# The last v convolution into a score bank, and exponentials that wait for one bank

## The chip, the cores and the metric

The program runs on all 8 cores of one Trainium2 chip, each on one image of a batch of 8. The cores exchange nothing. The metric is the device time of the slowest core. The kernel before takes 136.68 us (median of 3 runs, 136.53 to 136.82).

## The reference

Each core holds one image x of 64 rows, 128 columns and 32 channels (H, W, C). Biases are added to every convolution and have their own inputs.

```
x = x + attention(group_norm(x))        # group_norm: 32 groups of one channel over H and W
x = x + scan(group_norm(x))

attention(X): q, k, v = three 3x3 convolutions of X, dilation 2, SAME, 32 channels each, plus bias
              for every row h: softmax over columns of (q[h] @ k[h].T), times v[h]
scan(X):      h = 0; for the columns w from the last to the first:
                  h = relu(conv1d over the 64 rows, 5 taps, of (X[:, w] + h) + b); out[:, w] = h
```

## The kernel before, in words

The work has three stages. The first loads x and computes the statistics of the first group norm. The second is attention over 8 groups of 8 image rows (NG = 8, groups 0 to 7). The third is the scan over 128 columns, in 8 chunks of 16, and it can start only when the second group norm, which needs every group's result, has given its scale and shift.

Every fp32 product is replaced by products of a high fp16 part and a low fp16 part. So each value that TensorE (PE) multiplies exists twice, and the low parts are made by VectorE (DVE) or GpSimd (POOL) as "full minus high".

One group g of attention goes through these steps, and each engine has its own hand-written order of them:

- PE `conv_qk(g)`: 9 matmuls of 512 columns; ScalarE (ACT) evacuates twice (`evac_qk`), DVE copies the high part, POOL makes the low part `qkl`, and DMAs move the parts to other partitions (`k_moved`, `ql_moved`, `kl_moved`; for groups 0, 1 and 7 POOL issues the last of these itself, L372).
- PE `scores(g)`: 8 matmuls of 128 columns into the two banks of ps_s; DVE `row_max(g)` (L832) takes the row maxima of both banks in one instruction.
- PE `shifted_scores(g)`: the products again with all parts, 16 matmuls, and then 8 that add the negated maxima (L1038, L1044, L1049), into two banks: those of ps_t, for group 6 ps_qk and ps_t[0], for group 7 ps_t[1] and ps_qk (`shifted_bank`). ACT takes the exponential twice, in fp32 (pt) and fp16 (ph); for groups 5, 6 and 7 bank by bank (L552, L553), signalled by exp_half after the first bank and exp_done after the second. The low part pl = pt - ph is DVE's for groups 0 to 4, and for group 5 DVE's second bank (L838) and POOL's first (L403); for groups 6 and 7 it is POOL's, bank by bank.
- PE `conv_v(g)`: 36 matmuls of 64 columns into ps_v (L952); ACT evacuates the high part (`evac_v`, L510), DVE makes the low part (`lo_v`, L805). ps_v is one bank, so `conv_v(g)` waits until `lo_v(g - 1)` has read it (v_done).
- PE `values(g)`: 24 matmuls of 33 columns into ps_o (L952 too, as both call the helper `products`); DVE normalises (`normed`: a reciprocal at L797 and a product at L799). PE `to_rows(g)` transposes the result into ps_x (L1080). DVE `residual(g)` (L791) adds it to x in place, and `stats2(g)` (L811) takes the statistics of the result. `values(g)` needs the product of `normed(g - 1)`, as both use ps_o.

After group 7, DVE aggregates: `first_parts` has already reduced the statistics of the first groups to one mean and variance (L647 to L651: a bn_aggr and three small instructions), `last_parts` (L657) copies those of the remaining groups as they are, PE's `gather` (L958) spreads them over the partitions, and DVE's second bn_aggr (L664) reads one row of them. For one group norm this row holds 4 times 15 numbers (4 partition groups; 3 numbers from `first_parts` and 6 for each of 2 remaining groups). Then come a dozen short instructions up to `affine`, and the scan.

In the scan PE and DVE hand each column to each other (L1193, L909, L918); nothing of it is touched by the change.

The two last calls of the group loop on PE, groups 6 and 7, do nothing; their work stands behind the loop, written out call by call. DVE's order for the last groups is written out in the same way.

## Time and profile before

| what | value |
|---|---|
| median of 3 runs | 136.68 us (136.53 to 136.82) |
| the profiled execution | 136.59 us |
| its span on the slowest core, core 3 | 134.7 us (other cores 133.0 to 134.5) |
| mean granted TensorE clock | 0.732 on core 3, 0.727 to 0.739 over the cores |
| PE, DVE, ACT, POOL busy | 88%, 73%, 67%, 31% of the span |
| chain that ended last (page, section 4), shares of the span | PE 64%, DVE 12%, ACT 12%, issue 6%, DMA 3% |
| attention's end | last reciprocal of DVE at 61.88 us |
| second group norm | 61.88 us to the first state of the scan at 68.00 us |
| scan | 68.00 us to the end |

The profiled execution's own time is 1.9 us longer than its longest span; that much lies outside the instructions. A busy share is an average over the three stages. The granted clock is 1.0 in attention and 0.5 in the scan, so its mean says where it fell, not how high it was in a stage. The page cuts the span into 40 slices of 3.37 us; PEclk there reads 9 up to slice 18, 7 in slice 19 and 5 from then on.

Times in the rows are microseconds from the span's start on core 3 unless another core is named. PE's matmuls are pipelined: the start of one operation's first matmul to the start of the next operation's is the time it takes from PE, and the lengths overlap.

### The profile page before, as it was taken

To read this page: it belongs to the slowest core of one execution; us is meant where nothing else is said; L and a number is where in the kernel's file an instruction comes from. 1 tells how busy PE (TensorE), PEld (TensorE's weight loads), DVE (VectorE), ACT (ScalarE), POOL (GpSimd) and SP (SyncE) were. 2 spreads that over 40 slices of the span, in tenths; PEclk is the share of its full clock that TensorE was granted. 3 is DMA by queue.
4 is the path that set the end of the run, shared out by engine and by line. 5 is a ranking of instruction groups with operands and counts; after the bars stand their busy time and mean duration, and the time that the engine had idled before them with its cause. 6 is when DMAs were issued, how large, how long until landed. Compare 5 with 4: busy or idle time off the path is not lost.

```text
span 134.7 us, 4580 instructions; the slowest of 8 cores (133.0 to 134.7 us)
## 1 busy us (share of the span) xinstructions
PE 118.3 (88%) x1850; PEld 82.7 (61%) x1850; DVE 98.4 (73%) x406; ACT 90.3 (67%) x171; POOL 42.3 (31%) x79
## 2 busy tenths in 40 slices
PE   3998799999999999875288889798999999999991
PEld 1343355575766858663176667686777868677661
DVE  6867836778998898989665666667777777777772
ACT  4006898899998859783199979796967859442000
POOL 6910448407803206772061131313112221300200
PEclk9999999999999999997555555555555555555555
DMA  3999401211111111100000001010101010010101
GB/s 105 217 252 321 170 20 54 73 39 32 37 51 35 36 52 39 34 0 5 0 0 2 5 0 45 0 45 0 40 5 45 5 40 0 5 40 5 40 0 40
DMA packets 5544, 6.51 MB, mean 48 GB/s; under 512 B 1138, under 2 KB 3892, under 8 KB 5524
## 3 DMA queue, kind: packets, MB, share of 16 engines
q1 hardware_dynamic: 5332, 6.04, 15.4%
q8 instruction: 14, 0.23, 0.7%
q0 software_dynamic: 192, 0.20, 0.5%
q14 instruction: 6, 0.05, 0.1%
HBM read 3.57 MB, written 1.08 MB: 35 GB/s over the span
## 4 chain that ended last, share of the span: by engine, by line
PE 64%; DVE 12%; ACT 12%; issue 6%; DMA 3%; POOL 1%; SPq 0%; ACTq 0%; DVEq 0%; POOLq 0%
PE ps_s L1193 7%; PE ps_t L1193 7%; PE ps_s L964 6%; PE ps_qk L984 5%; PE ps_v L1193 5%; PE ps_o L1193 4%; PE ps_qk L1193 4%; PE ps_v L952 4%; PE ps_x L1193 4%; DMA qq<-qkl 3%; PE ps_o L952 2%; PE ps_s L1146 2%; PE ps_t L1049 2%; DVE gr_hi L909 2%; PE ps_t L1146 2%
## 5 line engine op out<-in xcount | busy, mean ns | idle before, releaser
L368 POOL TENSOR_TENSOR qkl<-qk,qq 128x512 f16<-128x512 f32 x8 | 9.2, 1156 | 21.4 <-ACT qk L502 13.1
L964 PE MATMUL ps_s<-xl 128*128 128x512 f16 x34 | 10.7, 481 | 2.1 <-DVE xl L692 2.1
L599 ACT ACTIVATE res<-xo,wtb 64x128 f32<-64x128 f32 x16 | 8.2, 510 | 5.7 <-POOL og L436 5.5
L832 DVE TENSOR_REDUCE nmax<-ps_s 128x8 bf16<-128x1024 f32 x8 | 9.7, 1214 | 0.7 <-PE ps_s L1009 0.7
L569 ACT ACTIVATE xlh<-xo,affine 64x128 f16<-64x128 f32 x15 | 9.1, 604 | 1.4 <-DVE affine L688 1.1
L515 ACT ACTIVATE gst<-gst,eps 128x1 f32<-128x1 f32 x2 | 0.6, 295 | 12.9 <-DVE gst L664 12.9
L436 POOL TENSOR_TENSOR og<-og,res 128x264 f32<-128x264 f32 x7 | 5.2, 740 | 12.6 <-ACT og L610 12.5
L964 PEld LDWEIGHTS ps_s<-xl 128*128 128x128 f16 x34 | 4.0, 123 | 7.5 <-issue 3.8
L783 DVE TENSOR_TENSOR xl<-xn,xh 128x512 f16<-128x512 f32 x8 | 6.4, 796 | 3.0 <-ACT xh L491 2.6
L426 POOL TENSOR_TENSOR xrl<-xr,xrh 128x128 f16<-128x128 f32 x7 | 2.9, 420 | 17.8 <-ACT xr L569 17.8
L569 ACT ACTIVATE xl<-xo,affine 64x128 f32<-64x128 f32 x14 | 8.4, 601 | 0.2
L952 PE MATMUL ps_v<-wh,xh 128*128 128x64 f16 x96 | 8.1, 193 | 0.4 <-DVE vl L805 0.2
L838 DVE TENSOR_TENSOR pl<-pt,ph 128x1024 f16<-128x1024 f32 (+1 forms) x6 | 7.8, 1307 | 0.6 <-ACT ph L549 0.4
L952 PE MATMUL ps_v<-wlo,xh 128*128 128x64 f16 x96 | 8.0, 193 | 0.0
L952 PE MATMUL ps_v<-wh,xl 128*128 128x64 f16 x96 | 8.0, 193 | 0.0
L501 ACT ACTIVATE kk<-ps_qk,bqk,scales 128x512 f16<-128x512 f32 x7 | 5.5, 781 | 3.3 <-PE ps_qk L984 2.9
L429 POOL TENSOR_TENSOR xll<-xl,xlh 128x136 f16<-128x136 f32 x7 | 3.1, 441 | 14.4 <-ACT xl L569 14.4
L403 POOL TENSOR_TENSOR pl<-pt,ph 128x512 f16<-128x512 f32 x5 | 5.8, 1161 | 1.7 <-ACT ph L553 1.7
L952 PE MATMUL ps_o<-vh,ph 128*128 128x33 f16 x64 | 5.8, 179 | 0.5 <-DVE pl L838 0.5
L984 PE MATMUL ps_qk<-xh,wh 128*128 128x512 f16 x21 | 5.7, 380 | 0.6 <-ACT xh L479 0.6
L548 ACT ACTIVATE pt<-ps_t,s_scale 128x1024 f32<-128x1024 f32 x5 | 5.6, 1126 | 0.5 <-PE ps_t L1049 0.5
L952 PEld LDWEIGHTS ps_v<-wh,xh 128*128 128x128 f16 x96 | 5.1, 98 | 1.4 <-DVE vl L805 0.7
(294 smaller groups left out, 443.8 us busy)
## 6 DMA issues: line engine op xcount, KB each, us to landing
raw<-x_taps SPq DMA_DIRECT2D x8, 256.0 KB, 7.8
out<-og SPq DMA_DIRECT2D x8, 132.0 KB, 1.8
xo<-x_rows SPq DMA_DIRECT2D x3, 256.0 KB, 4.0
kk<-kk SPq DMA_DIRECT2D x16, 32.0 KB, 1.9
qq<-qkl SPq DMA_DIRECT2D x16, 32.0 KB, 1.9
kl<-qkl SPq DMA_DIRECT2D x10, 32.0 KB, 1.9
wtb<-w_conv SPq DMA_DIRECT2D x1, 289.0 KB, 6.2
xo<-x_rows SPq DMA_DIRECT2D x2, 128.0 KB, 5.3
```

Of the source, the lines that this page charges most:

```text
L368: nc.gpsimd.tensor_tensor(qkl[s][:], qk[s % 2][:], qq[s][:], ALU.subtract).then_inc(qkl_done, 1)
L403: nc.gpsimd.tensor_tensor(pl[s][:, j], pt[s][:, j], ph[s][:, j], ALU.subtract).then_inc(pl_pool, 1)
L548: nc.scalar.activation(pt[s2][:], ps_t[:], ACT.Exp, scale=s_scale[:])
L569: return nc.scalar.activation(to, columns(frm, chunk, odd), ACT.Identity, bias=bi2[frm, 0:1], scale=sc2[frm, 0:1])
L599: nc.scalar.activation(late[to, :, t0:t0 + COLS], columns(frm, chunk, 1), ACT.Identity, bias=bv[frm])
L783: nc.vector.tensor_tensor(xl[s][:, :, DIL:DIL + W], xn[:, s % 2], xh[s][:, :, DIL:DIL + W], ALU.subtract).then_inc(lo_done, 1)
L832: nc.vector.tensor_reduce(nmax[s][:], ps_s[:], AX_X, ALU.max, negate=True).then_inc(max_done, 1)
L838: nc.vector.tensor_tensor(pl[s][:, halves], pt[s][:, halves], ph[s][:, halves], ALU.subtract).then_inc(pl_done, 1)
L952: last = nc.tensor.matmul(out_ap, lhsT, rhs, start=(n == 0), stop=(n == len(pairs) - 1))
L964: nc.tensor.matmul(ps_s[:, 0].rearrange("p t w -> p (t w)"), xl[3][:, 0, 0:P], xl[3][:, :, 0:W], start=True, stop=True)
L984: last = nc.tensor.matmul(conv_bank(g), w_[:, d, for_qk], x_[s][:, :, DIL * d:DIL * d + W], start=(w_ is wh and x_ is xh and d == 0), stop ...
L1193: mm = nc.tensor.matmul(acc(n), w_[:, d, :], state[:, d:d + width], start=False, stop=last and d == 1, skip_group_check=True)
```

## The change

It touches the end of attention only, from group 5 on.

- PE: `conv_v(6)` goes from behind `scores(6)` to behind `scores(7)`; `to_rows(4)` goes ahead of `scores(7)`; `shifted_scores(7)` goes ahead of `values(5)`.
- `conv_v(7)` writes ps_s[1], the second score bank, instead of ps_v (`value_bank`), and waits for the last `row_max` (max_done) instead of `lo_v(6)` (v_done). ACT and DVE read it there.
- For groups 6 and 7 PE signals shifted_half once the first bank has its maxima, and ACT's exponentials of that bank wait for this instead of for both banks.
- ACT: `evac_v(6)` goes behind the exponentials of group 6 instead of those of group 5.
- Group 5's low parts: DVE takes the first bank (waiting for exp_half) and POOL the second (waiting for exp_done).
- DVE: `lo_v(6)` goes behind `residual(4)` and `stats2(4)`; `first_parts` goes directly behind it and covers 5 groups instead of 6, so `last_parts` copies 3 groups instead of 2 and the row that is gathered grows from 60 to 84 numbers; `lo_v(7)` goes ahead of `normed(6)`.

```diff
@@ -125,7 +125,7 @@
         identb = sb("identb", [P, P], BF16)
         same = sb("same", [P, R, C])
         own = sb("own", [P, R])
-        parts = [sb("parts0", [P, R, 15]), sb("parts1", [P, R, 15])]
+        parts = [sb("parts0", [P, R, 15]), sb("parts1", [P, R, 21])]
 
         signs = sb("signs", [P, 3])
         base = [sb("base0", [P, 4]), sb("base1", [P, 2])]
...
@@ -186,6 +185,11 @@
             return ps_t[:, j]
 
 
+        def value_bank(g):
+            bank = ps_s[:, 1].rearrange("p t w -> p (t w)") if g == NG - 1 else ps_v[:]
+            return bank[:, 0:2 * TP * C]
+
+
         def width_of(n):
             return LCOLS if n % 2 == 0 else COLS
 
...
@@ -409,7 +413,7 @@
                     split_scan_weights()
 
             over_groups(pool, step)
-            lo_exp(NG - 3, 1, 0)
+            lo_exp(NG - 3, 1, 1)
             lo_exp(NG - 2, 0, 0)
             lo_exp(NG - 2, 0, 1)
             lo_exp(NG - 1, 1, 0)
...
@@ -507,7 +511,8 @@
 
                 if not isinstance(g, int) or g >= 2:
                     act.wait_ge(pv_mm, g - 1)
-                nc.scalar.activation(vh[s][:, :, 0:C], ps_vv, ACT.Copy, scale=V_SCALE).then_inc(vh_done, 1)
+                nc.scalar.activation(vh[s][:, :, 0:C], value_bank(g).rearrange("p (r f) -> p r f", f=C), ACT.Copy,
+                                     scale=V_SCALE).then_inc(vh_done, 1)
 
 
             def root(which):
...
@@ -543,12 +548,15 @@
                     hi(3, 3)
                     evac_v(1, 1)
 
-                act.wait_ge(shifted, g + 1)
+                if g < NG - 2:
+                    act.wait_ge(shifted, g + 1)
                 if g < NG - 3:
                     nc.scalar.activation(pt[s2][:], ps_t[:], ACT.Exp, scale=s_scale[:])
                     nc.scalar.activation(ph[s2][:], ps_t[:], ACT.Exp, scale=s_scale[:]).then_inc(exp_done, 1)
                 else:
                     for j, done in enumerate((exp_half, exp_done)):
+                        if g >= NG - 2:
+                            act.wait_ge(shifted if j else shifted_half, g + 1 if j else g - (NG - 3))
                         nc.scalar.activation(pt[s2][:, j], shifted_bank(g, j), ACT.Exp, scale=s_scale[:])
                         nc.scalar.activation(ph[s2][:, j], shifted_bank(g, j), ACT.Exp, scale=s_scale[:]).then_inc(done, 1)
                 if g == 0:
...
@@ -557,10 +565,10 @@
                     hi(g + 4, s)
                 if exists(g + 5):
                     normalise(g + 5, (s + 5) % 4, quarter + (s + 5) // 4)
-                if g and g < NG - 2:
+                if g and g < NG - 3:
                     evac_v(g + 1, 1 - s2)
-                if g == NG - 1:
-                    evac_v(g, 1)
+                if g >= NG - 2:
+                    evac_v(g, s2)
 
             over_groups(act, step)
 
...
@@ -802,8 +810,8 @@
 
             def lo_v(g, s):
                 dve.wait_ge(vh_done, g + 1)
-                nc.vector.scalar_tensor_tensor(vl[s][:, :, 0:C], ps_vv, V_SCALE, vh[s][:, :, 0:C],
-                                               ALU.mult, ALU.subtract).then_inc(v_done, 1)
+                nc.vector.scalar_tensor_tensor(vl[s][:, :, 0:C], value_bank(g).rearrange("p (r f) -> p r f", f=C), V_SCALE,
+                                               vh[s][:, :, 0:C], ALU.mult, ALU.subtract).then_inc(v_done, 1)
 
 
             def stats2(g):
...
@@ -834,7 +842,10 @@
 
             def lo_exp(g, s, halves=slice(0, 2)):
 
-                dve.wait_ge(exp_done, g + 1)
+                if g == NG - 3:
+                    dve.wait_ge(exp_half, 1)
+                else:
+                    dve.wait_ge(exp_done, g + 1)
                 nc.vector.tensor_tensor(pl[s][:, halves], pt[s][:, halves], ph[s][:, halves], ALU.subtract).then_inc(pl_done, 1)
 
             lo_v(0, 0)
...
@@ -866,18 +877,18 @@
             over_groups(dve, step)
             row_max(NG - 2, 0)
             normed(NG - 4, 0)
-            lo_exp(NG - 3, 1, slice(1, 2))
+            lo_exp(NG - 3, 1, slice(0, 1))
             row_max(NG - 1, 1)
-            lo_v(NG - 2, 0)
             residual(NG - 4, 0)
             stats2(NG - 4)
+            lo_v(NG - 2, 0)
+            dve.wait_ge(bn2, NG - 3)
+            first_parts(1, bst[:, 0:NG - 3, :])
             normed(NG - 3, 1)
             residual(NG - 3, 1)
             stats2(NG - 3)
+            lo_v(NG - 1, 1)
             normed(NG - 2, 0)
-            lo_v(NG - 1, 1)
-            dve.wait_ge(bn2, NG - 2)
-            first_parts(1, bst[:, 0:NG - 2, :])
             residual(NG - 2, 0)
             dve.wait_ge(pv_mm, NG)
             nc.vector.reciprocal(rs[1][:], ps_ov[:, :, C]).then_inc(recip, 1)
...
@@ -896,7 +907,7 @@
             stats2(NG - 1)
 
             dve.wait_ge(bn2, NG)
-            last_parts(1, bst[:, NG - 2:NG, :])
+            last_parts(1, bst[:, NG - 3:NG, :])
             gathered(1)
             corrected(1, gn2_ok)
 
...
@@ -989,12 +1000,14 @@
             def conv_v(g, s):
                 if g == 0:
                     pe.wait_ge(split_ok, 2)
-                if not isinstance(g, int) or g >= 1:
+                if g == NG - 1:
+                    pe.wait_ge(max_done, NG)
+                elif not isinstance(g, int) or g >= 1:
                     pe.wait_ge(v_done, g)
                 for tp in range(TP):
                     pairs = [(x_[s][:, tp, DIL * d:DIL * d + W], w_[:, d, for_v])
                              for w_, x_ in ((wh, xh), (wlo, xh), (wh, xl)) for d in range(KW)]
-                    last = products(ps_v[:, 64 * tp:64 * tp + 64], pairs)
+                    last = products(value_bank(g)[:, 64 * tp:64 * tp + 64], pairs)
                 last.then_inc(v_mm, 1)
 
 
...
@@ -1048,6 +1060,8 @@
                     for tp in range(TP):
                         last = nc.tensor.matmul(shifted_bank(g, j)[:, tp, :], nmax[s % 2][:, j, tp:tp + 1].to_broadcast([P, P]), identb[:],
                                                 start=False, stop=(tp == TP - 1), skip_group_check=True)
+                    if j == 0 and g >= NG - 2:
+                        last.then_inc(shifted_half, 1)
                 last.then_inc(shifted, 1)
 
 
...
@@ -1113,16 +1127,18 @@
                 shifted_scores(g, s, quarter)
                 if g == NG - 3:
                     scores(g + 1, (s + 1) % 4, (g + 1) // 4)
-                conv_v(g + 1, (s + 1) % 4)
+                else:
+                    conv_v(g + 1, (s + 1) % 4)
                 if not isinstance(g, int) or g >= 1:
                     values(g - 1, 1 - s2)
 
             over_groups(pe, step)
             shifted_scores(NG - 2, (NG - 2) % 4, (NG - 2) // 4)
+            to_rows(NG - 4, 0)
             scores(NG - 1, (NG - 1) % 4, (NG - 1) // 4)
-            to_rows(NG - 4, 0)
+            conv_v(NG - 2, (NG - 2) % 4)
+            shifted_scores(NG - 1, (NG - 1) % 4, (NG - 1) // 4)
             values(NG - 3, 1)
-            shifted_scores(NG - 1, (NG - 1) % 4, (NG - 1) // 4)
             conv_v(NG - 1, (NG - 1) % 4)
             to_rows(NG - 3, 1)
             values(NG - 2, 0)
```

The first place is PE after the maxima of group 6 have been added. Buffer numbers stand behind the names: on0 is group 4's normalised result, kk3 and qq3 belong to group 7, vh1 and ph1 to group 5, xh2 to group 6. Before:

```order
L1009 MATMUL ps_s<-kk3,qq3 128x128 [waits max_done,k_moved3]
L1009 MATMUL ps_s<-kk3,qq3 128x128 x7
L1080 MATMUL ps_x<-ident,on0 128x128 [waits resid,norm_done]
L1080 MATMUL ps_x<-ident,on0 128x128
L952 MATMUL ps_o<-vh1,ph1 128x33 [waits v_done,norm_done,pl_pool,pl_done]
L952 MATMUL ps_o<-vl1,ph1 128x33
```

And now:

```order
L1094 MATMUL ps_x<-ident,on0 128x128 [waits resid,norm_done]
L1094 MATMUL ps_x<-ident,on0 128x128
L1022 MATMUL ps_s<-kk3,qq3 128x128 [waits max_done,k_moved3]
L1022 MATMUL ps_s<-kk3,qq3 128x128 x7
L963 MATMUL ps_v<-wh,xh2 128x64 [waits v_done]
L963 MATMUL ps_v<-wh,xh2 128x64 x2
```

The transposes of group 4 and the scores of group 7 have changed places, and `conv_v(6)` stands where `values(5)` stood.

The second place is PE at the end of `shifted_scores(7)`. Before:

```order
L1049 MATMUL ps_t<-identb,nmax1 128x128 [waits max_done]
L1049 MATMUL ps_t<-identb,nmax1 128x128 x3
L1049 MATMUL ps_qk<-identb,nmax1 128x128 x4
L952 MATMUL ps_v<-wh,xh3 128x64 [waits v_done]
L952 MATMUL ps_v<-wh,xh3 128x64 x2
```

And now:

```order
L1061 MATMUL ps_t<-identb,nmax1 128x128 [waits max_done]
L1061 MATMUL ps_t<-identb,nmax1 128x128 x3
L1061 MATMUL ps_qk<-identb,nmax1 128x128 x4
L963 MATMUL ps_o<-vh1,ph1 128x33 [waits v_done,norm_done,pl_pool,pl_done]
L963 MATMUL ps_o<-vl1,ph1 128x33
```

`values(5)` has come between the shifted scores of group 7 and `conv_v(7)`, which follows it.

The third place is DVE from the normalisation of group 5 (rs1, on1) to that of group 6 (rs0, on0); vl1 is group 7's. Before:

```order
L797 RECIPROCAL rs1<-ps_o 128x8 [waits pv_mm]
L799 TENSOR_TENSOR on1<-ps_o,rs1 128x256 [waits recip]
L791 SCALAR_TENSOR_TENSOR xo<-ps_x,unscale_v,xo 128x256 [waits t_mm]
L811 BN_STATS bst<-xo 128x6 [waits resid]
L797 RECIPROCAL rs0<-ps_o 128x8 [waits pv_mm]
L799 TENSOR_TENSOR on0<-ps_o,rs0 128x256 [waits recip]
L805 SCALAR_TENSOR_TENSOR vl1<-ps_v,vh1 128x8x32 [waits vh_done]
L647 BN_AGGR first<-bst 128x2 [waits bn2]
L649 TENSOR_SCALAR parts1<-own,first 128x4 [waits chain]
```

And now, from the bn_aggr on:

```order
L655 BN_AGGR first<-bst 128x2 [waits bn2]
L657 TENSOR_SCALAR parts1<-own,first 128x4 [waits chain]
L658 TENSOR_SCALAR parts1<-own,first 128x4
L659 TENSOR_SCALAR parts1<-own 128x4
L805 RECIPROCAL rs1<-ps_o 128x8 [waits pv_mm]
L807 TENSOR_TENSOR on1<-ps_o,rs1 128x256 [waits recip]
L799 SCALAR_TENSOR_TENSOR xo<-ps_x,unscale_v,xo 128x256 [waits t_mm]
L819 BN_STATS bst<-xo 128x6 [waits resid]
L813 SCALAR_TENSOR_TENSOR vl1<-ps_s,vh1 128x8x32 [waits vh_done]
L805 RECIPROCAL rs0<-ps_o 128x8 [waits pv_mm]
L807 TENSOR_TENSOR on0<-ps_o,rs0 128x256 [waits recip]
```

The bn_aggr and its three small instructions have left the place behind the normalisation of group 6 and stand ahead of that of group 5, and group 7's `lo_v` has gone from behind the normalisation of group 6 to ahead of it.

## Rows read from the trace of the kernel before

**Rows 1.** Timeline, PE: start, length, engine, line, out<-in, count, idle before.

```profile
53.09 0.23 PE L1038 MATMUL ps_qk<-qq,kk 64*128 64x128 f16 x1
...
54.30 0.40 PE L1009 MATMUL ps_s<-kk,qq 32*128 32x128 f16 x8
54.63 0.44 PE L1080 MATMUL ps_x<-ident,on 128*128 128x128 f32 x2
55.58 0.19 PE L952 MATMUL ps_o<-vh,ph 128*128 128x33 f16 x1 [0.51 <-DVE pl L838]
...
56.28 0.23 PE L1038 MATMUL ps_t<-qq,kk 64*128 64x128 f16 x1
...
57.39 0.25 PE L952 MATMUL ps_v<-wh,xh 128*128 128x64 f16 x3
...
58.46 0.44 PE L1080 MATMUL ps_x<-ident,on 128*128 128x128 f32 x2
58.73 0.18 PE L952 MATMUL ps_o<-vh,ph 128*128 128x33 f16 x1
...
60.50 0.44 PE L1080 MATMUL ps_x<-ident,on 128*128 128x128 f32 x2 [1.00 <-DVE on L799]
60.88 0.19 PE L952 MATMUL ps_o<-vh,ph 128*128 128x33 f16 x1
```

**Rows 2.** Timeline, ACT, end of attention.

```profile
51.76 0.68 ACT L553 ACTIVATE ph<-ps_t,s_scale 128x512 f16<-128x512 f32 x1
...
57.65 0.69 ACT L552 ACTIVATE pt<-ps_t,s_scale 128x512 f32<-128x512 f32 x1 [0.76 <-PE ps_qk L1049]
...
59.95 0.41 ACT L510 ACTIVATE vh<-ps_v 128x256 f16<-128x256 f32 x1
```

**Rows 3.** Timeline, DVE, end of attention.

```profile
51.56 1.21 DVE L832 TENSOR_REDUCE nmax<-ps_s 128x8 bf16<-128x1024 f32 x1
...
53.78 1.74 DVE L838 TENSOR_TENSOR pl<-pt,ph 128x512 f16<-128x512 f32 x1
55.45 1.21 DVE L832 TENSOR_REDUCE nmax<-ps_s 128x8 bf16<-128x1024 f32 x1
...
58.94 0.48 DVE L791 SCALAR_TENSOR_TENSOR xo<-ps_x,unscale_v,xo 128x256 f32<-128x256 f32 x1 [0.53 <-PE ps_x L1080]
...
59.80 0.19 DVE L797 RECIPROCAL rs<-ps_o 128x8 f32<-128x8 f32 x1
...
60.39 0.43 DVE L805 SCALAR_TENSOR_TENSOR vl<-ps_v,vh 128x256 f16<-128x256 f32 x1
60.73 0.31 DVE L647 BATCH_NORM_AGGREGATE first<-bst 128x2 f32<-128x36 f32 x1
...
61.46 0.47 DVE L791 SCALAR_TENSOR_TENSOR xo<-ps_x,unscale_v,xo 128x256 f32<-128x256 f32 x1
61.88 0.21 DVE L883 RECIPROCAL rs<-ps_o 128x8 f32<-128x8 f32 x1
```

**Rows 4.** Timeline, POOL, end of attention.

```profile
52.73 1.04 POOL L372 DMA_DIRECT2D kl<-qkl  x2 [0.29 <-POOL qkl L368]
53.79 1.18 POOL L403 TENSOR_TENSOR pl<-pt,ph 128x512 f16<-128x512 f32 x1
...
59.00 2.32 POOL L403 TENSOR_TENSOR pl<-pt,ph 128x512 f16<-128x512 f32 x2 [0.88 <-ACT ph L553]
```

**Rows 5.** DMA issues: size of one, median time to landing.

```profile
kl<-qkl POOLq DMA_DIRECT2D x6, 32.0 KB, 1.8
```

**Rows 6.** Windows, core 0: PE, PEld, DVE, ACT, POOL busy, PEclk, DMA share, GB/s.

```profile
61.00:62.00 1.00, 0.28 (x4) 0.27 (x2) 0.96 (x5) 0.07 (x1) 0.00 (x0) 0.52 0.00 0
```

**Rows 7.** Timeline, DVE of core 0: its last reciprocal of attention.

```profile
61.08 0.21 DVE L883 RECIPROCAL rs<-ps_o 128x8 f32<-128x8 f32 x1
```

**Rows 8.** Timeline, PE and DVE, the second group norm.

```profile
64.57 0.65 PE L958 MATMUL ps_x<-parts,same 128*128 128x60 f32 x2 [1.35 <-DVE parts L657]
...
65.26 0.43 DVE L664 BATCH_NORM_AGGREGATE gst<-ps_x 128x2 f32<-128x60 f32 x1 [0.84 <-PE ps_x L958]
```

More of the change, by code:

```diff
@@ L169, in build @@
         ps_ov = ps_o[:, 0:GROWS * (C + 1)].rearrange("p (r f) -> p r f", f=C + 1)
-        ps_vv = ps_v[:, 0:2 * TP * C].rearrange("p (r f) -> p r f", f=C)
         bv = bias[:, 1:2]
@@ L233, in build @@
         qq_done = sem("qq_done"); k_moved = [sem(f"k_moved{s}") for s in range(4)]; ql_moved = [sem(f"ql_moved{s}") for s in range(4)]; kl_moved = [sem(f"kl_moved{s}") for s in range(4)]; kl_by_pool = [sem(f"kl_by_pool{i}") for i in range(len(BY_POOL))]
-        v_done = sem("v_done"); s_mm = sem("s_mm"); max_done = sem("max_done"); shifted = sem("shifted")
+        v_done = sem("v_done"); s_mm = sem("s_mm"); max_done = sem("max_done"); shifted = sem("shifted"); shifted_half = sem("shifted_half")
         exp_done = sem("exp_done"); exp_half = sem("exp_half"); pl_done = sem("pl_done"); pl_pool = sem("pl_pool"); norm_first = sem("norm_first"); t_first = sem("t_first"); resid_first = sem("resid_first"); vh_done = sem("vh_done"); pv_mm = sem("pv_mm"); recip = sem("recip"); norm_done = sem("norm_done")
```

## The prediction

> **What bounds the kernel now.** I read the views in this order. First the page's chain of waits: PE has 64% of it, DVE and ACT 12% each, DMA 3% (the table above has its line). That is an average over three stages, and the change lies in one of them, so it only says that transfers bound little. Then the timelines of the four engines over the end of attention, 51 to 62 us, next to each other. The reader is to look in them for the starts that carry a wait in brackets. PE has two such waits there: 0.51 us for DVE's low part ahead of `values(5)` at 55.58, and 1.00 us for DVE's product ahead of `to_rows(6)` at 60.50 [rows 1]. ACT waits 0.76 us ahead of group 7's exponentials at 57.65 [rows 2]. The end of the stage is DVE's last reciprocal at 61.88, which waits for `values(7)` [rows 3]; all that follows hangs on it. Going back from there: `values(7)` starts at 60.88, just after `lo_v(7)` (60.39 + 0.43); this follows the normalisation of group 6 from 59.80, which follows `residual(5)` at 58.94, which waits for `to_rows(5)`, which PE starts at 58.46, right behind `conv_v(7)` at 57.39 and `shifted_scores(7)` at 56.28 [rows 1, 3]. So the last stretch is PE up to 58.46 and then a chain that goes to DVE and back. The question is when `to_rows(5)` starts after the change, and how long the chain is from there.
>
> **The change on PE, step by step.** Up to 51.4 us nothing differs. `conv_v(6)` leaves, `values(4)` moves up, and then `shifted_scores(6)` can start as soon as the first bank of group 5's exponentials is free: 51.76 + 0.68 = 52.44, with 0.06 for the signal 52.50, instead of 53.09 [rows 1, 2]. Spacings, start to start: a block of shifted scores takes 1.11 (56.28 to 57.39) when matmuls over all rows of the array follow, and 1.21 (53.09 to 54.30) when the short ones of scores follow, so I charge 0.10 for each such changeover; scores 0.33 (54.30 to 54.63); `to_rows` 0.27 (58.46 to 58.73); `conv_v` 1.07 (57.39 to 58.46); `values` 0.70 with the changeover behind it (55.58 to 56.28), so 0.60 without [all rows 1]. Then:
> `to_rows(4)` 52.50 + 1.11 = 53.61; `scores(7)` + 0.27 + 0.10 = 53.98; `conv_v(6)` + 0.33 = 54.31; `shifted_scores(7)` + 1.07 + 0.10 = 55.48, which is 0.80 earlier than 56.28; `values(5)` + 1.11 = 56.59; `conv_v(7)` + 0.60 = 57.19; `to_rows(5)` + 1.07 = 58.26, which is 0.20 earlier than 58.46.
> So of the 0.80 us of lead, 0.60 is paid back at once, because `values(5)` now stands between `shifted_scores(7)` and `conv_v(7)`.
>
> **What has to be ready for that.** Group 7's maxima: its scores end about 54.4, so `row_max(7)` runs from there for 1.21 to 55.6, against 55.45 to 56.66 before [rows 3]; the maxima are added from 55.48 + 0.66 = 56.1 (the last 0.45 of the block), so they are in time. This holds only if DVE's half of group 5's low part is out of the way, which takes 1.74 us before [rows 3]. Its row beside POOL's explains this: both start within 0.01 us (53.78, 53.79), POOL takes its usual 1.18, to 54.97, and DVE ends at 55.52, 0.55 after that [rows 3, 4]. So DVE stood still until POOL was done, and its own work is about 0.6. After the change, DVE waits for the first bank only. It comes free of `row_max(6)` at 52.77 (51.56 + 1.21), normalises group 4 (0.59, by 59.80 to 60.39) and starts about 53.3, half a microsecond ahead of POOL, whose turn comes at 53.79 behind its DMAs. I take 0.6, to 53.9; the bounds are 0.55 and 1.74.
> The Trainium skill, "SBUF — State Buffer", section "SBUF: two separate sides", says that the port pair the two engines share is an exclusive lock, which goes to whichever starts first, and that the other blocks for the whole instruction. The row of 1.74 us agrees. The same section warns that descriptors of a DMA issued by GpSimd can wait for that pair, and POOL issues its two transfers of `kl` from 52.73 to 53.77 [rows 4], across DVE's new place. By the rows alone, the second is issued at about 53.25 and lands 1.8 us later [rows 5], at 55.05, while PE needs it at 55.48 + 0.33 = 55.81; by the rule it could be up to 0.6 later, 55.7, which still is in time. The sum is the same either way.
> ACT: the exponentials of group 6 lose `evac_v(6)` ahead of them and the wait for the second bank, and those of group 7 can start about 56.5 instead of 57.65. Four take 57.65 to 59.95 = 2.30 [rows 2], so `evac_v(7)` runs 58.8 to 59.2, and POOL's last low part ends about 1 us before 61.32 (59.00 + 2.32) [rows 4]. Both are off the path: this is what shifted_half brings, and I count it as nothing except where `values(7)` waited for POOL, below. Were the cover gone, it would be worth at most the 0.76 us that ACT waited.
>
> **The chain behind `to_rows(5)`.** `residual(5)` starts 0.48 later (58.46 to 58.94): 58.74. It and `stats2(5)` take 0.86 (58.94 to 59.80): 59.60. Now `lo_v(7)` comes first, 0.34 (60.39 to 60.73): 59.94. Then normalisation to `to_rows(6)`, 0.70 (59.80 to 60.50): 60.64. `values(7)` + 0.27 = 60.91, since its low part is ready. Before, it was 60.88: the order costs back what was left, since `to_rows(6)` now waits for `lo_v(7)` as well. But the second half of `values(7)` waited for POOL's 61.32, and 61.88 is 0.56 after that, of which 0.06 is the signal; so the block of 24 is 0.30 + 0.50 = 0.80, and the last reciprocal comes at 61.71, 0.17 earlier than 61.88 [rows 1, 3, 4]. `first_parts` (60.73 to 61.46 = 0.73) ran ahead of `residual(6)` and ends just before 61.88 with it; it goes to a place ahead of `normed(5)`. There DVE is done at about 57.5 (`row_max(7)` to 55.6, then 0.86 + 0.34 + 0.73), and the product of group 5 is ready at 58.1, 0.15 ahead of `to_rows(5)`. So it is hidden, but with that little to spare.
>
> **The longer gathered row.** This lies on the path, behind the last reciprocal. A bn_aggr of 36 numbers takes 0.31, of 60 0.43 [rows 3, 8], so 84 take 0.55: +0.12. The gathering matmul takes 0.65 for 60 columns [rows 8]; 24 more cost between 0 and 0.26 (all of it in proportion), and I take 0.07, nearer to the lower end, because most of a small matmul's length is fixed in the rows (33 columns 0.18, 128 columns 0.22 to 0.23 [rows 1]). `last_parts` copies 24 more numbers per partition: 0.02. Together +0.21, between +0.12 and +0.40.
>
> **Sum.** -0.17 + 0.21 = +0.04 us. Own time of the profiled execution 136.59, so 136.63; it was 0.09 under the median of 136.68, which gives 136.72. I forecast **136.7 us**, no change that can be measured. A measurement of this kernel can tell about 0.2%, 0.27 us. With the width between its bounds and 0.15 on the PE spacings the forecast's own range is 136.4 to 137.1.
>
> **Rivals.**
> A, slower: TensorE's clock falls earlier. It goes from 2.4 to 1.2 GHz at this point of every core. On core 0 the granted clock of 61 to 62 us is 0.52 [rows 6], so it fell at about 61.04, just ahead of that core's last reciprocal at 61.08 [rows 7], with PE thinly used around its wait of 1.00 us [rows 1]. Core 0 is 0.8 us ahead of core 3 there. After the change this wait grows: `values(6)` ends its issue at 58.26 + 0.27 + 0.60 = 59.13 and PE next works at 60.64, 1.51 against (60.50 - 59.33) 1.17. If the fall comes ahead of `values(7)`, its 24 matmuls issue at half the speed: 0.60 more, 0.3 if it falls in the middle. Time 136.7 + 0.3 to 0.6: 137.2. It decides when a fall lies before about 61.4 on core 3's scale on the slowest core. Against it: the work between is the same, and a core whose clock falls early need not be the slowest. Chance 0.2.
> B, faster: the lead of the shifted scores comes through. If `to_rows(5)` and the normalisation of group 6 were not held by `values(5)` and `lo_v(7)`, the last reciprocal would keep its distance of 5.60 from 56.28 (61.88 - 56.28) and come 0.80 earlier; -0.80 + 0.21 = -0.59, 136.1. For it: PE's wait of 1.00 us shows slack in the order. Against it: DVE's product is what PE waits for, and it moved by little. Chance 0.15, with partial forms of it.
> C, slower: the lock falls the other way. If DVE's subtraction starts after 53.79, it ends at 55.5 as before, `row_max(7)` ends at 56.66, the maxima are added from 56.72, and `values(5)` starts 0.45 later, 57.17 instead of 56.59: +0.58, 137.3. It needs DVE half a microsecond later than worked out. Chance 0.1.
>
> **Numbers.** Forecast 0.55, of which 0.03 faster, 0.47 same, 0.05 slower; A 0.2 (0.04 same, 0.16 slower); B 0.15 (0.14 faster, 0.01 same); C 0.1, slower. Faster 0.17, same 0.52, slower 0.31. The range reaches to B's and over C's: 136.1 to 137.4.
>
> **What would show it.** Right: `shifted_scores(7)` starts about 55.5 and `values(5)` directly behind it; DVE's half of group 5 takes about 0.6; no wait of PE is left ahead of `values(5)`; PE waits over 1.2 us ahead of `to_rows(6)`; the last reciprocal is within 0.2 us of 61.7, counted from the same start; the second bn_aggr takes 0.55. Wrong: a last reciprocal before 61.4, a DVE half of 1.7 us, a clock at half speed ahead of `values(7)`, or a bn_aggr no longer than 0.45.

## The result and the profile after

The changed kernel takes 137.25 us (median of 5 runs, 137.11 to 137.77) against 136.68 us for the kernel before, run beside it (5 runs). The ratio is 1.0042, with a 95% interval of 1.0025 to 1.0059: slower by 0.57 us, more than a measurement of this kernel leaves open. The profiled execution took 137.11 us. Medians here and below are over all executions, while the ratios and intervals leave out the few in which a whole execution ran slowed (one of e4's, one of e6's and one of before's), so a ratio is not the quotient of two medians.

The page of the changed kernel shows its span (here of core 4), the busy time of the engines, the granted clock over 40 slices of 3.38 us, and the chain that ended last:

```profile
span 135.2 us, 4580 instructions; the slowest of 8 cores (133.6 to 135.2 us)
...
PE 118.0 (87%) x1850; PEld 83.1 (61%) x1850; DVE 98.1 (73%) x406; ACT 90.2 (67%) x171; POOL 42.3 (31%) x79
...
PEclk9999999999999999995555555555555555555555
...
PE 62%; ACT 14%; DVE 11%; issue 6%; DMA 4%; SPq 1%; DVEq 0%; ACTq 0%
```

PEclk reads 9 for 18 slices and 5 from the 19th on, where the page of before has a 7 in slice 19: on the slowest core the clock falls earlier. The busy times hardly differ; the loss is in waits.

The slowest core is 4 now and was 3 before, and cores start attention at slightly different times. So I put all of them on one scale: the last `row_max` but one (of group 6), which no edit touches, starts at 51.56 on core 3 of before [rows 3] and at 50.80 on core 4 of after. To times of after below, 0.76 us is added for comparison; "on the old scale" means that, and for other cores and kernels the same start is used.

DVE's timeline after (start, length, engine, line, out<-in, count, idle before it and what ended this):

```profile
50.80 1.21 DVE L840 TENSOR_REDUCE nmax<-ps_s 128x8 bf16<-128x1024 f32 x1
...
52.49 0.68 DVE L849 TENSOR_TENSOR pl<-pt,ph 128x512 f16<-128x512 f32 x1
53.65 1.22 DVE L840 TENSOR_REDUCE nmax<-ps_s 128x8 bf16<-128x1024 f32 x1 [0.48 <-PE ps_s L1022]
...
57.92 0.48 DVE L799 SCALAR_TENSOR_TENSOR xo<-ps_x,unscale_v,xo 128x256 f32<-128x256 f32 x1 [0.54 <-PE ps_x L1094]
...
59.34 0.43 DVE L813 SCALAR_TENSOR_TENSOR vl<-ps_s,vh 128x256 f16<-128x256 f32 x1 [0.47 <-ACT vh L514]
59.68 0.20 DVE L805 RECIPROCAL rs<-ps_o 128x8 f32<-128x8 f32 x1
...
61.80 0.21 DVE L894 RECIPROCAL rs<-ps_o 128x8 f32<-128x8 f32 x1 [0.20 <-PE ps_o L963]
...
65.26 0.54 DVE L672 BATCH_NORM_AGGREGATE gst<-ps_x 128x2 f32<-128x84 f32 x1 [0.88 <-PE ps_x L969]
```

In this order they are: maxima of group 6; low part of group 5; maxima of group 7; `residual(5)`; `lo_v(7)`; reciprocal of group 6; the last reciprocal; the second bn_aggr. The answer to DVE's 1.74 us [rows 3] is 0.68 us, and it starts at 53.25 on the old scale. The new thing is the wait in brackets: 0.47 us ahead of `lo_v(7)`, for ACT. The last reciprocal stands at 62.56 on the old scale, against 61.88. The bn_aggr has gone from 0.43 to 0.54.

ACT's timeline after: `evac_v(6)`, the first exponential of group 7, `evac_v(7)`:

```profile
55.23 0.40 ACT L514 ACTIVATE vh<-ps_v 128x256 f16<-128x256 f32 x1
56.61 0.69 ACT L560 ACTIVATE pt<-ps_t,s_scale 128x512 f32<-128x512 f32 x1 [0.98 <-PE ps_o L963]
...
58.91 0.40 ACT L514 ACTIVATE vh<-ps_s 128x256 f16<-128x256 f32 x1
```

The exponentials of group 7 were released by ps_o, that is by `values`, 0.98 us after ACT had become free. PE's timeline after, which answers to [rows 1]:

```profile
51.78 0.21 PE L1050 MATMUL ps_qk<-qq,kk 64*128 64x128 f16 x1 [0.42 <-issue]
...
52.90 0.39 PE L1094 MATMUL ps_x<-ident,on 128*128 128x128 f32 x2
53.22 0.40 PE L1022 MATMUL ps_s<-kk,qq 32*128 32x128 f16 x8
53.54 0.26 PE L963 MATMUL ps_v<-wh,xh 128*128 128x64 f16 x3
...
54.70 0.23 PE L1050 MATMUL ps_t<-qq,kk 64*128 64x128 f16 x1
...
55.81 0.18 PE L963 MATMUL ps_o<-vh,ph 128*128 128x33 f16 x1
...
56.42 0.25 PE L963 MATMUL ps_s<-wh,xh 128*128 128x64 f16 x3
...
57.47 0.41 PE L1094 MATMUL ps_x<-ident,on 128*128 128x128 f32 x2
...
60.39 0.69 PE L1094 MATMUL ps_x<-ident,on 128*128 128x128 f32 x2 [1.91 <-DVE on L807]
60.88 0.23 PE L963 MATMUL ps_o<-vh,ph 128*128 128x33 f16 x1
...
64.52 0.69 PE L969 MATMUL ps_x<-parts,same 128*128 128x84 f32 x2 [1.38 <-DVE parts L665]
```

These are `shifted_scores(6)`, `to_rows(4)`, `scores(7)`, `conv_v(6)`, `shifted_scores(7)`, `values(5)`, `conv_v(7)`, `to_rows(5)`, `to_rows(6)`, `values(7)` and the gather. PE waits for no other engine from 51.78 to `values(6)`, and then it waits 1.91 us ahead of `to_rows(6)`, where it waited 1.00 us before.

The scan itself is not slower: from its first state to the end of the span the eight cores take 66.5 to 67.2 us after and 66.6 to 67.3 before. The first state comes at 68.38 to 68.86 on the old scale, against 67.60 to 68.00 before, so the whole loss lies ahead of the scan.

### The profile page after: what moved, and what is told of

It reads as the page before. It is cut to its first block, busy times and chain, and to the rows that moved or that the text cites. A ratio compares the mean times of both kernels' runs of the same rounds, so it can differ in the third digit from the quotient of the medians.

```text
span 135.2 us, 4580 instructions; the slowest of 8 cores (133.6 to 135.2 us)
## 1 busy us (share of the span) xinstructions
PE 118.0 (87%) x1850; PEld 83.1 (61%) x1850; DVE 98.1 (73%) x406; ACT 90.2 (67%) x171; POOL 42.3 (31%) x79
## 3 DMA queue, kind: packets, MB, share of 16 engines
HBM read 3.57 MB, written 1.08 MB: 34 GB/s over the span
## 4 chain that ended last, share of the span: by engine, by line
PE 62%; ACT 14%; DVE 11%; issue 6%; DMA 4%; SPq 1%; DVEq 0%; ACTq 0%
PE ps_t L1209 7%; PE ps_s L1209 7%; PE ps_qk L995 6%; PE ps_v L1209 4%; PE ps_o L1209 4%; DMA xo<-x_rows 4%; PE ps_qk L1209 4%; PE ps_v L963 4%; PE ps_x L1209 4%; PE ps_o L963 3%; PE ps_s L1162 2%; PE ps_t L1162 2%; ACT xn L476 2%; ACT ph L555 2%; PE ps_t L1061 2%
## 5 line engine op out<-in xcount | busy, mean ns | idle before, releaser
L975 PE MATMUL ps_s<-xl 128*128 128x512 f16 x34 | 9.6, 442 | 2.1 <-DVE xl L700 2.1
L963 PE MATMUL ps_v<-wh,xh 128*128 128x64 f16 x84 | 7.1, 194 | 0.4 <-DVE vl L813 0.2
L963 PE MATMUL ps_v<-wh,xl 128*128 128x64 f16 x84 | 7.0, 193 | 0.0
L963 PE MATMUL ps_v<-wlo,xh 128*128 128x64 f16 x84 | 7.0, 193 | 0.0
L849 DVE TENSOR_TENSOR pl<-pt,ph 128x1024 f16<-128x1024 f32 (+1 forms) x6 | 6.8, 1129 | 0.1
L995 PE MATMUL ps_qk<-xl,wh 128*128 128x512 f16 x21 | 5.7, 379 | 0.2 <-DVE xl L791 0.2
L963 PE MATMUL ps_o<-vl,ph 128*128 128x33 f16 x64 | 5.8, 179 | 0.0
```

Of the source, the lines that this page charges most:

```text
L849: nc.vector.tensor_tensor(pl[s][:, halves], pt[s][:, halves], ph[s][:, halves], ALU.subtract).then_inc(pl_done, 1)
L963: last = nc.tensor.matmul(out_ap, lhsT, rhs, start=(n == 0), stop=(n == len(pairs) - 1))
L975: nc.tensor.matmul(ps_s[:, 0].rearrange("p t w -> p (t w)"), xl[3][:, 0, 0:P], xl[3][:, :, 0:W], start=True, stop=True)
L995: last = nc.tensor.matmul(conv_bank(g), w_[:, d, for_qk], x_[s][:, :, DIL * d:DIL * d + W], start=(w_ is wh and x_ is xh and d == 0), stop ...
```

## Why the exponentials of group 7 waited

pt and ph, into which ACT writes the exponentials, are pairs of buffers. Group 7 overwrites those of group 5, so ACT waits until `values(5)` has read them (`act.wait_ge(pv_mm, g - 1)` at the head of its step). Before, `values(5)` ran ahead of `shifted_scores(7)`, and this wait was over long before the scores came. The change puts `values(5)` behind `shifted_scores(7)`, so the wait is the later one. That gives a theory with three parts, each in numbers of the old scale: ACT's wait moves `lo_v(7)` from 59.60, as predicted, to 60.10, and the last reciprocal with it, as `lo_v(7)` now stands ahead of the normalisation of group 6; the longer row costs its 0.2; and on the cores where TensorE's clock falls early something more is lost. The rivals are that the clock alone does it, or the row alone.

The windows of the changed kernel on core 4 and then on core 7 (length, then PE, PEld, DVE, ACT, POOL busy, PEclk, DMA share, GB/s):

```profile
60.00:61.00 1.00, 0.61 (x5) 0.54 (x6) 0.34 (x1) 0.81 (x2) 0.27 (x1) 0.68 0.00 0
61.00:62.00 1.00, 0.77 (x25) 0.66 (x23) 0.68 (x2) 0.00 (x0) 0.00 (x0) 0.50 0.00 0
```

```profile
61.00:62.00 1.00, 0.60 (x25) 0.50 (x20) 0.81 (x3) 0.00 (x0) 0.00 (x0) 1.00 0.00 0
```

On core 4 the granted clock is 0.68 over 60 to 61 us, so it fell from 2.4 to 1.2 GHz at about 60.36, just ahead of the transposes and values of the last groups. On core 7 it was still 1.00 over 61 to 62 us. These are core 7's reciprocal of group 6, the start of its `values(7)` and its last reciprocal:

```profile
59.86 0.20 DVE L805 RECIPROCAL rs<-ps_o 128x8 f32<-128x8 f32 x1
...
60.84 0.18 PE L963 MATMUL ps_o<-vh,ph 128*128 128x33 f16 x1
...
61.64 0.21 DVE L894 RECIPROCAL rs<-ps_o 128x8 f32<-128x8 f32 x1
```

The distance between the two reciprocals is 1.78 us on core 7 and 2.12 us on core 4 (59.68 to 61.80). So an early fall cost up to 0.34 us there. PE's rows say in what: on core 4 the transposes of `to_rows(6)` take 0.49 us up to `values(7)` (60.39 to 60.88) and the 24 matmuls of `values(7)` 0.70 us from the first start to the last (60.88 to 61.58); on core 7 they take 0.27 (60.57 to 60.84) and 0.59 (60.84 to 61.43). Read off in the same way, the last reciprocal stands on the old scale at 62.23 on core 7, at 62.26 on core 0, and at 62.56 on cores 4 and 5, with the others between; before, it stood at 61.86 to 61.88 on all eight.

## Experiments

All ratios are to the kernel before, run on the same chip.

| run | edit, in words | median us | ratio (95% interval) | last reciprocal, old scale |
|---|---|---|---|---|
| changed kernel | | 137.25 | 1.0042 (1.0025 to 1.0059) | 62.23 to 62.56 |
| e1_third_buffers | third pair of pt, ph | 136.46 | 0.9997 (0.9985 to 1.0009) | 61.66 |
| e2_lo_v_behind | lo_v(7) behind the normalisation | 136.61 | 1.0002 (0.9988 to 1.0016) | 61.60 |
| e3_long_row | before, with the longer row | 136.84 | 1.0027 (1.0013 to 1.0042) | 61.88 |
| e4_warm | fillers ahead of to_rows(6) | 136.95 | 1.0019 (1.0006 to 1.0033) | 62.23 |
| e5_order | e1 and another order on DVE | 136.19 | 0.9966 (0.9950 to 0.9982) | 61.15 |
| e6_order_warm | e5 with fillers in four waits | 136.12 | 0.9979 (0.9951 to 1.0008) | 61.15 |
| e7_before_warm | before, with the same fillers | 136.64 | 1.0002 (0.9977 to 1.0028) | 61.87 |
| e8_both_banks | changed, exponentials wait for both banks | 137.31 | 1.0054 (1.0031 to 1.0076) | 62.22 to 62.57 |

Before ran at 136.59 us beside e1 to e4 and at 136.56 beside e5 to e8.

**e1_third_buffers**

```diff
-        pt = [sb(f"pt{s}", [P, 2, TP, W]) for s in range(2)]
-        ph = [sb(f"ph{s}", [P, 2, TP, W], F16) for s in range(2)]
+        pt = [sb(f"pt{s}", [P, 2, TP, W]) for s in range(3)]
+        ph = [sb(f"ph{s}", [P, 2, TP, W], F16) for s in range(3)]
...
-                if not isinstance(g, int) or g >= 2:
+                e2 = 2 if g == NG - 1 else s2
+                if 2 <= g < NG - 1:
                     act.wait_ge(pv_mm, g - 1)
```

(ACT, POOL and `values` use buffer 2 for group 7.)

> The changed kernel, with a third pair of buffers for the exponentials of group 7, so that ScalarE needs not wait for the values of group 5. Theory (ScalarE's wait): group 7's exponentials start about 0.85 us earlier, lo_v(7) no longer waits 0.47 us, and the last reciprocal comes 0.45 to 0.5 us earlier; time 137.25 - 0.45 = 136.8. Rival (TensorE's clock falls early): lo_v(7) may move, but the time stays at 137.0 to 137.25, as the values of group 7 still run at half speed on some cores. Rival (longer gathered row is all of it): no change, 137.25.

ACT (first exponential of group 7, `evac_v(7)`), then DVE (`lo_v(7)`, reciprocal of group 6, last reciprocal), on core 1, whose scale is 0.25 behind the old one:

```profile
56.30 0.69 ACT L562 ACTIVATE pt<-ps_t,s_scale 128x512 f32<-128x512 f32 x1 [0.16 <-PE ps_t L1063]
...
58.60 0.40 ACT L515 ACTIVATE vh<-ps_s 128x256 f16<-128x256 f32 x1
```

```profile
59.30 0.41 DVE L815 SCALAR_TENSOR_TENSOR vl<-ps_s,vh 128x256 f16<-128x256 f32 x1
59.62 0.20 DVE L807 RECIPROCAL rs<-ps_o 128x8 f32<-128x8 f32 x1
...
61.41 0.21 DVE L896 RECIPROCAL rs<-ps_o 128x8 f32<-128x8 f32 x1
```

ACT starts at 56.55 on the old scale, released by the scores, and `lo_v(7)` has no wait. The last reciprocal comes at 61.66. That is 0.57 earlier than core 7 of the changed kernel, and the whole loss is gone: the kernel is at before's time. The gain was larger than the 0.45 expected for two reasons: `lo_v(7)` alone comes 0.56 earlier (59.55 against 60.11), and the cores with an early fall of the clock gain more, as none of the eight has one here (0.57 to 0.90 us at the last reciprocal).

**e2_lo_v_behind**

```diff
-            lo_v(NG - 1, 1)
             normed(NG - 2, 0)
+            lo_v(NG - 1, 1)
```

> The changed kernel, with lo_v(7) behind the normalisation of group 6 again, as before the change; ScalarE's wait stays. Theory (ScalarE's wait reaches the path only through lo_v(7) standing ahead of the normalisation): the normalisation of group 6 starts 0.85 us earlier, TensorE then waits for lo_v(7) until about where it starts now, the last reciprocal is 0.7 to 0.85 us earlier than in the changed kernel, 137.25 - 0.75 = 136.5. Rival (clock): 137.0 or more. Rival (longer row): 137.25.

DVE on core 7 (0.32 behind the old scale): reciprocal of group 6, `lo_v(7)`, last reciprocal:

```profile
59.23 0.19 DVE L805 RECIPROCAL rs<-ps_o 128x8 f32<-128x8 f32 x1
...
59.80 0.42 DVE L813 SCALAR_TENSOR_TENSOR vl<-ps_s,vh 128x256 f16<-128x256 f32 x1
...
61.28 0.21 DVE L894 RECIPROCAL rs<-ps_o 128x8 f32<-128x8 f32 x1 [0.39 <-PE ps_o L963]
```

The wait for ACT is still there in the code, but by the time DVE has normalised group 6 it is over, and the last reciprocal is at 61.60. Putting one instruction back removes the loss as fully as the third buffers do, within the intervals. So ACT's delay reaches the path only through `lo_v(7)` standing ahead of the normalisation. The time is 0.1 above what was expected; the expectation took more from the normalisation's 0.9 us of lead than `lo_v(7)`, which cannot start before ACT's 60.1, lets through.

**e3_long_row**

```diff
-            dve.wait_ge(bn2, NG - 2)
-            first_parts(1, bst[:, 0:NG - 2, :])
+            dve.wait_ge(bn2, NG - 3)
+            first_parts(1, bst[:, 0:NG - 3, :])
...
-            last_parts(1, bst[:, NG - 2:NG, :])
+            last_parts(1, bst[:, NG - 3:NG, :])
```

(The tile that holds the row, parts1, grows as in the change.)

> The kernel before, with only the longer gathered row: first_parts, in its old place, covers 5 groups and last_parts copies 3. Theory (the row costs 0.18 us on the path: bn_aggr 0.54 against 0.43, the rest in the gather and the copy): 136.68 + 0.18 = 136.86. If ScalarE's wait or the clock were all of the loss: 136.68.

DVE on core 1: last reciprocal, second bn_aggr, first state of the scan:

```profile
61.69 0.21 DVE L883 RECIPROCAL rs<-ps_o 128x8 f32<-128x8 f32 x1
...
65.01 0.54 DVE L664 BATCH_NORM_AGGREGATE gst<-ps_x 128x2 f32<-128x84 f32 x1 [0.88 <-PE ps_x L958]
...
67.85 0.18 DVE L909 TENSOR_SCALAR gl_hi<-ps_s 128x17 f16<-128x17 f32 x1
```

How long it takes from the last reciprocal to the first state depends on when the core's clock falls, and each kernel shows three lengths: 5.88, about 6.16 (this core) and 6.29 us here, 5.72, 5.97 and 6.12 us before, the shortest where the fall comes last. Like with like the row costs 0.16 to 0.19 us. The interval of the ratio allows 0.18 to 0.57 us, so the trace is the better measure here: about 0.18 us, as expected. The median, 0.25 us over before, does not contradict it.

**e4_warm**

```diff
             values(NG - 2, 0)
+            keep_warm(5)
             to_rows(NG - 2, 0)
```

> The changed kernel, with 5 matmuls of 512 columns, whose result nobody reads, while TensorE waits ahead of to_rows(6) (at most 1.1 us of a wait of 1.9 us). Rival (the early fall of TensorE's clock is what costs): the clock no longer falls ahead of the values of group 7 on any core, and the time goes down by 0.3 to 0.5 us, to 136.8 to 136.95. Theory (ScalarE's wait): the clock may fall later, which takes at most 0.3 us off some cores; the median goes down by 0.0 to 0.2, 137.05 to 137.25, and lo_v(7) waits 0.47 us as it does now.

DVE on core 6 (`lo_v(7)`, reciprocal of group 6, last reciprocal), then the windows of the same core:

```profile
59.18 0.43 DVE L813 SCALAR_TENSOR_TENSOR vl<-ps_s,vh 128x256 f16<-128x256 f32 x1 [0.47 <-ACT vh L514]
59.52 0.20 DVE L805 RECIPROCAL rs<-ps_o 128x8 f32<-128x8 f32 x1
...
61.31 0.21 DVE L894 RECIPROCAL rs<-ps_o 128x8 f32<-128x8 f32 x1
```

```profile
60.00:61.00 1.00, 0.77 (x22) 0.76 (x23) 0.47 (x2) 0.65 (x2) 0.11 (x1) 1.00 0.00 0
61.00:62.00 1.00, 0.28 (x12) 0.21 (x8) 0.85 (x5) 0.00 (x0) 0.00 (x0) 1.00 0.00 0
```

`lo_v(7)` waits 0.47 us as it does in the changed kernel, and the last reciprocal is at 62.22 to 62.24 on all eight cores: what the changed kernel has on its undisturbed core. The clock stays high through the last values. The median is 0.3 us lower than that of the changed kernel (the intervals just overlap). By its number this is the rival's 136.8 to 136.95, and more than the theory allowed. What speaks against the clock alone is the trace, in which the wait and 0.35 us at the last reciprocal remain with the clock high. The trace also shows two things that the fillers give: up to 0.33 us on the cores where the clock fell early, and a clock that now falls so late that the group norm too runs partly at 2.4 GHz (5.87 to 6.16 us from the last reciprocal to the first state, against 6.29 on seven cores of the changed kernel). The second is more than before had, so the 0.3 us is not all loss undone, and how it divides stays open. The fall is thus a real part of the loss and not all of it; 0.26 us over before (ratio 1.0019) remain without it.

**e5_order**

```diff
             residual(NG - 3, 1)
-            stats2(NG - 3)
-            lo_v(NG - 1, 1)
             normed(NG - 2, 0)
+            lo_v(NG - 1, 1)
+            stats2(NG - 3)
```

> The changed kernel with the third pair of exponential buffers, and with DVE's order residual(5), normalisation of group 6, lo_v(7), stats2(5), so that only what the normalisation needs stands ahead of it. Theory (what is left of the loss is DVE work ahead of the normalisation of group 6): it starts at about 59.3 on core 3's old scale instead of 59.87 with the third buffers alone, the last reciprocal comes at 61.2 instead of 61.66, and the time is 0.5 us under before: 136.1. Rival (TensorE is what the last reciprocal waits for): no gain on the third buffers alone, 136.5.

DVE on the slowest core, 3: `residual(5)`, reciprocal and product of group 6, `lo_v(7)`, `stats2(5)`, `residual(6)`, last reciprocal:

```profile
58.63 0.48 DVE L801 SCALAR_TENSOR_TENSOR xo<-ps_x,unscale_v,xo 128x256 f32<-128x256 f32 x1 [0.53 <-PE ps_x L1097]
59.23 0.21 DVE L807 RECIPROCAL rs<-ps_o 128x8 f32<-128x8 f32 x1
59.47 0.42 DVE L809 TENSOR_TENSOR on<-ps_o,rs 128x256 f32<-128x256 f32 x1
59.81 0.42 DVE L815 SCALAR_TENSOR_TENSOR vl<-ps_s,vh 128x256 f16<-128x256 f32 x1
60.14 0.42 DVE L821 BATCH_NORM_STATS2 bst<-xo 128x6 f32<-128x256 f32 x1
60.48 0.47 DVE L801 SCALAR_TENSOR_TENSOR xo<-ps_x,unscale_v,xo 128x256 f32<-128x256 f32 x1
61.09 0.21 DVE L896 RECIPROCAL rs<-ps_o 128x8 f32<-128x8 f32 x1 [0.15 <-PE ps_o L965]
```

Only `residual(5)` stands ahead of the normalisation now. It starts at 59.28 on the old scale, as worked out, and the last reciprocal is at 61.15. This version is faster than both kernels, 136.19 us, 0.34% under before (0.18% to 0.50%), though it still carries the longer row. The last reciprocal still waits 0.15 us for `values(7)`, but `values(7)` itself came earlier with DVE's new order, so it was this order and not TensorE's own work that set the time. The median gained 0.37 us on before, less than the 0.5 expected.

**e6_order_warm and e7_before_warm**

```diff
             values(NG - 2, 0)
+            keep_warm_v(3)
             to_rows(NG - 2, 0)
             values(NG - 1, 1)
+            keep_warm_v(3)
...
+            keep_warm_v(5)
             pe.wait_ge(resid, NG)
             gather(1)
+            keep_warm_v(5)
```

(`keep_warm_v` is `keep_warm` into ps_v; in e7 the first is into ps_s and the second has 2 matmuls.)

> As the run before, with TensorE kept busy in its waits by 3, 3, 5 and 5 matmuls of 512 columns that nobody reads: ahead of to_rows(6), behind the values of group 7, ahead of the gather, behind it. Theory (the clock's fall between attention and scan costs up to 0.4 us of the second group norm): from the last reciprocal to the first state of the scan 5.9 us on all cores instead of 5.9 to 6.3, and 0.2 to 0.3 us less time than the run before: 135.8. Rival (the fillers stand in the way, or the clock falls all the same): as the run before or slower, 136.1 to 136.6.

> The kernel before, with the same fillers (3, 2, 5 and 5 matmuls) and nothing else. It prices the clock's fall in the old order. Theory: 0.15 to 0.3 us faster than before, 136.35. Rival (a core whose clock falls late is not the slowest one, and the fall costs nothing in the median): 136.6.

The slowest core of e7, a window:

```profile
66.00:67.00 1.00, 0.27 (x3) 0.15 (x3) 0.86 (x3) 0.75 (x2) 0.63 (x1) 1.00 0.00 0
```

At 66 to 67 us the granted clock is still 1.00, where every kernel without these fillers has 0.50. From the last reciprocal to the first state of the scan e7 takes 5.72 us on all eight cores (before: 5.72 on core 2, 5.97 on cores 4 and 7, 6.11 or 6.12 on the other five) and e6 5.86 to 5.88. So the fall costs up to 0.40 us of this stretch, as the theory says. But the medians do not show it. e7's 136.64 is the rival's number, at a ratio of 1.0002, though its interval is wide enough (0.9977) to hold the 0.3 us expected; e6 missed its 135.8 and is not told apart from e5. In e7's profiled execution (136.32 us) the gain does reach the end: the longest span is 134.2 us against 134.7. e6's profiled execution is its longest, 137.51 us, and one transfer makes it so: on core 3 the span ends 4.11 us after DVE's last instruction, when the last output transfer has landed, where this takes 2.2 to 2.6 us on the other seven cores and on every core of all the other traces. The scan up to DVE's last instruction takes 64.4 to 64.9 us on all eight, as elsewhere. Whether e6's three other executions of 136.9 us and more have the same cause is not shown. What eats the gain in the median, or whether it is only the spread of these runs, stays open.

**e8_both_banks**

```diff
-                if g < NG - 2:
-                    act.wait_ge(shifted, g + 1)
+                act.wait_ge(shifted, g + 1)
...
-                        if g >= NG - 2:
-                            act.wait_ge(shifted if j else shifted_half, g + 1 if j else g - (NG - 3))
```

> The changed kernel, with the exponentials of groups 6 and 7 waiting for both banks again. Theory (ScalarE's start for group 7 is set by the wait for the values of group 5, so the earlier signal is worth nothing there, and for group 6 it only moves lo_v(6), which has 0.15 us to spare): 137.25 as the changed kernel, at most 0.1 more. Rival (the signal per bank is worth what ScalarE waited before): 0.2 to 0.4 us slower than the changed kernel, 137.5 or more.

ACT on core 4 (0.20 behind the old scale), first exponential of group 6 and of group 7:

```profile
53.72 0.69 ACT L557 ACTIVATE pt<-ps_qk,s_scale 128x512 f32<-128x512 f32 x1 [0.32 <-PE ps_t L1058]
...
57.17 0.69 ACT L557 ACTIVATE pt<-ps_t,s_scale 128x512 f32<-128x512 f32 x1 [0.76 <-PE ps_o L960]
```

Group 6's exponentials now wait 0.32 us for the second bank. Group 7's start at 57.37 on the old scale, to the hundredth where they start in the changed kernel, since ps_o releases them either way. The time cannot be told from the changed kernel's (1.0054 against 1.0042, with intervals that overlap). So the signal per bank, which the change adds, is worth nothing that can be measured in this order.

## Why the prediction was right or wrong

The forecast was 136.7 us, no measurable change, with 0.52 on it; the kernel is slower, 137.25. It lies in the full range given, 136.1 to 137.4, only because this was drawn wide enough for the rivals; the forecast's own range ended at 137.1. That it is inside is luck and no merit of the forecast's mechanism.

- PE's steps hold. On the old scale `shifted_scores(7)` starts at 55.46 (predicted 55.48), `values(5)` at 56.57 (56.59), `conv_v(7)` at 57.18 (57.19), `to_rows(5)` at 58.23 (58.26). The lead of 0.80 us is paid back to 0.23, as worked out.
- DVE's half of group 5 holds. It starts at 53.25 and takes 0.68, 0.08 more than the value taken, ahead of POOL and not blocked. Rival C did not occur. POOL's own rows are these:

```profile
51.96 1.04 POOL L376 DMA_DIRECT2D kl<-qkl  x2 [0.29 <-POOL qkl L372]
53.02 3.57 POOL L407 TENSOR_TENSOR pl<-pt,ph 128x512 f16<-128x512 f32 x3
```

  Its two DMAs take 1.04 us across DVE's instruction, as they do before [rows 4]. So the warning of the Trainium skill, "SBUF — State Buffer", section "SBUF: two separate sides", that a DMA issued by GpSimd can wait for the shared port pair, does not come true for this subtraction. The lock itself, which the 1.74 us of before showed, cannot be seen in this order: POOL's first subtraction starts 0.15 us before DVE's is done, and by the rule of the Trainium skill, "SBUF — State Buffer", section "SBUF: two separate sides", it would stand still until then, but none of POOL's five takes more than 1.18 us, as before. The measurement decides, though spans on POOL are rough. (The row of 3.57 us spans three of them and an idle gap of 0.08 behind the first.)
- The step that failed is the one on ACT: "those of group 7 can start about 56.5 instead of 57.65". I took the scores as the only thing that ACT waits for and did not look for what else it waits on. They start at 57.37, when `values(5)`, which the change puts later, has released pt and ph. From there `evac_v(7)` runs at 59.67, not 58.8, `lo_v(7)` starts at 60.10, not 59.60, and all behind it is 0.50 late: 61.71 + 0.50 = 62.21, and 62.23 is measured. e1, which takes only this wait away, has the last reciprocal at 61.66, near the 61.71 of the sum, and is at before's time (0.9997), near the forecast: with the wait gone, the rest of the prediction's sum holds. I had called ACT's work "off the path" by a margin of 0.4 us that did not exist.
- The longer row: predicted +0.21, measured 0.18. The bn_aggr came as worked out (0.54, predicted 0.55), the gather was less than taken (0.69 for 84 columns against 0.65 for 60, +0.04 where +0.07 was taken).
- So the sum is +0.35 (61.88 to 62.23) + 0.18 = +0.53 where it was +0.04, and an early fall of the clock adds up to 0.34 by core. The median's +0.57 agrees, but its interval, 0.34 to 0.81 us, is too wide to say how much of the clock's part reaches it, as the cores of one execution also reach the last `row_max` but one 1.0 to 1.3 us apart.
- Rival A names the right time, 137.2, for a reason that explains only a part. The clock did fall ahead of the last values on some cores and cost up to 0.34 there, near the lower end of its "0.3 to 0.6", but not as it was priced: "its 24 matmuls issue at half the speed: 0.60 more" is wrong, as they took 0.70 us instead of 0.59, and the two transposes ahead of them, which the rival left out, lost 0.22. And PE's wait had grown to 1.91 us, where the prediction's sum gives 1.34 in the profile's count (its own 1.51 is counted from the last issue, in which way it is now 2.08), because of ACT's delay. That the missed wait made the early fall more likely is an inference, but the traces fit it: worked out from 1 us windows as the 60.36 above, the fall comes before 62.0 on the old scale, while `values(7)` still runs, on seven cores of the changed kernel, and with fillers in that wait (e4) on none, the earliest being at about 63.8. e4 without the fall is still slower than before; e1 without the wait is not.
- Rival B's idea, that the lead could come through, was not in the change as made, but e5 gets a part of it, by DVE's order.
- What would show it: the sign "PE waits over 1.2 us ahead of `to_rows(6)`" came true, at 1.91, and so seemed to say "right"; but the sum itself gives 1.34 in the same count, and the 0.57 above it said that the normalisation was late. A sign needs an upper bound too. The sign "last reciprocal within 0.2 us of 61.7" failed, at 62.23 to 62.56.

## What to carry to other kernels

When an instruction is moved later, ask who waits for its reads to end, not only who waits for its result: with a pair of buffers, the producer two groups on does. In a list of an engine's waits, each one has to be timed anew when its releaser moves, also those that had long been over. And on an in-order engine, an instruction that may wait (here `lo_v(7)`) does not belong ahead of the one that the path needs next; moving it back was worth as much as another pair of buffers (ratios 1.0002 and 0.9997).
